# Attention in a fused kernel: maxima and scores alternate on TensorE, value products are stacked, the PSUM banks are dealt out anew

**Profiler page.** How to read it: one execution, slowest core, us unless ns; L and a number is a source line. 1 busy time by engine, 2 the same in 40 slices (tenths; PEclk the granted TensorE clock), 3 DMA queues, 4 the chain that set the end, 5 groups by cost and what they waited for, 6 DMA issues and landing times. The chain is left out here.

```text
span 1460.5 us, 25418 instructions
## 1 busy us (share of the span) xinstructions
PE 1176.1 (81%) x6215; PEld 480.1 (33%) x6215; DVE 1041.4 (71%) x2613; ACT 805.5 (55%) x1622; POOL 489.3 (34%) x549
## 2 busy tenths in 40 slices
PE   5978882679889988988988999889888850987882
PEld 4754441112233233333333323323332220433330
DVE  7357771679888889989989979979899321355553
ACT  2323331028767677767767768768677740443431
POOL 6324432011233243233233233143142241245453
PEclk9998886559999799999999979989899885899996
DMA  4000001341242232332232232332331003344340
GB/s 140 2 1 0 0 0 35 52 89 49 42 103 55 51 93 56 59 94 54 59 93 55 59 82 52 74 81 46 80 81 24 16 15 145 107 134 134 114 145 6
DMA packets 97935, 94.14 MB, mean 64 GB/s; under 512 B 18909, under 2 KB 89246, under 8 KB 97832
## 3 DMA queue, kind: packets, MB, share of 16 engines
q1 hardware_dynamic: 91032, 80.19, 22.9%
q0 software_dynamic: 5504, 12.73, 2.5%
q10 hardware_dynamic: 1296, 0.20, 0.1%
HBM read 50.83 MB, written 42.92 MB: 64 GB/s over the span
## 5 line engine op out<-in xcount | busy, mean ns | idle before, releaser
L1278 DVE TENSOR_REDUCE a_mx<-ps_x 128x1 f32<-128x512 f32 x1024 | 644.9, 681 | 112.9 <-PE ps_x L932 104.3
L1006 ACT ACTIVATE a_prob<-ps_s 128x512 f32<-128x512 f32 x1024 | 549.8, 598 | 194.8 <-PE ps_s L939 182.4
L932 PE MATMUL ps_x<-ks,a_qs 48*128 48x512 bf16 x1024 | 285.9, 418 | 96.0 <-DVE a_mx L1278 59.4
L953 PE MATMUL ps_o<-a_prob,vaug 128*32 128x512 f32 x2048 | 290.1, 640 | 0.2 <-ACT a_prob L1006 0.2
L939 PE MATMUL ps_s<-a_qs,ks 50*128 50x512 bf16 x1024 | 247.4, 399 | 12.4 <-ACT a_prob L1006 12.2
L932 PEld LDWEIGHTS ps_x<-ks,a_qs 48*128 48x128 bf16 x1024 | 73.1, 94 | 427.9 <-DVE a_mx L1278 257.2
L1131 POOL DMA_INDIRECT rows<-a_row,a_pos_i x64 | 64.4, 1006 | 176.6 <-DVE a_pos_i L1253 151.8
L1408 POOL DMA_INDIRECT out<-e_result,e_ids x76 | 75.0, 987 | 98.1 <-DVE e_result L1584 76.5
L1070 POOL TENSOR_TENSOR a_rstd<-a_vareps,a_neghalf 128x4 f32<-128x4 f32 x16 | 16.6, 1038 | 233.9 <-DVE a_vareps L1184 233.9
L939 PEld LDWEIGHTS ps_s<-a_qs,ks 50*128 50x128 bf16 x1024 | 77.7, 95 | 48.8 <-ACT a_prob L1006 36.8
L1462 PE MATMUL ps_f<-e_x_t,e_w 128*128 128x512 f32 x152 | 72.4, 620 | 6.6 <-DMA e_biases<-biases_all 6.4
(11 more groups left out here) (211 smaller groups left out, 1601.6 us busy)
## 6 DMA issues: line engine op xcount, KB each, us to landing
stacks<-a_parts SPq DMA_DIRECT2D x192, 128.0 KB, 2.4
a_qs<-stacks SPq DMA_DIRECT2D x64, 192.0 KB, 4.6
ks<-stacks SPq DMA_DIRECT2D x64, 192.0 KB, 5.0
e_rows<-rows SPq DMA_DIRECT2D x19, 520.0 KB, 3.8
e_w<-in_L_ffn_W SPq DMA_DIRECT2D x38, 256.0 KB, 3.8
rows<-e_padding SPq DMA_DIRECT2D x7, 520.0 KB, 3.0
out<-e_result,e_ids POOLq DMA_INDIRECT x76, 3.4
maxima<-a_mparts SPq DMA_DIRECT2D x64, 8.0 KB, 1.5
```

The costliest lines, as they stand in the source:

```text
L932: pe.matmul(ps_x[:, n % BANKS, :], qs[1 - r][own, pair, qt * P:(qt + 1) * P], ks[1 - r][own, pair, :], start=True, stop=True).then_inc(mx_ ...
L953: mm = pe.matmul(ps_o[32 * j:32 * j + VW, :], vaug[r][:, kt, 4 * g + j, :], prob[:, v % RING, j, :], start=(kt == 0), stop=(kt == T - 1))
L1006: act.activation(prob[:, (s // 2) % RING, u % 4, :], ps_s[:, u % BANKS, :], ACT.Exp, scale=SCALE).then_inc(exp_done, EXP_STEP)
L1278: dve.tensor_reduce(mx[:, half, col:col + 1], ps_x[:, n % BANKS, :], AX.X, ALU.max)\
```

**Starting point.**

- median of 3 runs: 1462.63 us
- profiled execution, its own time: 1462.24 us
- its span in the trace: 1460.5 us
- mean granted clock: 0.892
- TensorE matmuls busy: 1176.1 us (81%)
- VectorE busy: 1041.4 us (71%)
- ScalarE busy: 805.5 us (55%)
- GpSimd busy: 489.3 us (34%)

**Computes.**

```python
# x: [16, 512, 128] f32
x = x + memory_layer(layernorm(x), ...)          # chunked recurrence, 8 chunks of 64; not touched
h = layernorm(x)
q, k, v = (h @ Wq + bq), (h @ Wk + bk), (h @ Wv + bv)      # each to [B, 512, 16 heads, 8]
probs = softmax(einsum('bqhd,bkhd->bhqk', q, k) * 8 ** -0.5)
a = einsum('bhqk,bkhd->bqhd', probs, v).reshape(B, 512, 128) @ Wo + bo
t = layer_norm(h + a, ln1_g, ln1_b)
expert = floor(t @ router_w + router_b) mod 4
f = sum_e where(expert == e, relu(t @ W1[e] + b1[e]) @ W2[e] + b2[e], 0)
out = x + layer_norm(t + f, ln2_g, ln2_b)
```

**Patch.**

- TensorE alternates one maximum product and one score product; the maxima take the two heads of a pair in the other order.
- Scores have two PSUM banks for three; the small products have two for one, each with a semaphore of its own.
- The value products of quads 0 to 2 accumulate in one PSUM tile: each quad's values stand in other columns of the 32 of `vaug` (the rest are zero), its ones in column 24 + g. Heads are dealt to quads by stride, through Wq, Wk and their biases loaded in permuted pieces. Quad 3 is a tile by itself. So there are two copies, two sets of four transposes and two normalisations per sequence, for four of each; the value copy is four.
- The small products have other slots. The router's chain is one instruction per slot; its last steps and the scatter of rows come one step later.
- Each bf16 part of q and k is written to DRAM as it is ready, and GpSimd's work is ordered anew.

```diff
-    MISC = (("mx1", 1, 0), ("vg", 3, 2), ("v", 4, 1), ("o3", 5, -1), ("at", 7, -1), ("z", 9, 2), ("wo", 11, -1),
-            ("q", 13, 2), ("k", 15, 2), ("mx0", 19, 1), ("o0", 21, 0), ("o1", 23, 0), ("rk", 27, -1), ("o2", 29, 0))
-    MIDDLE = 18
+    MISC = (("vg", 1, 2), ("ob", 4, -1), ("mx1", 5, 0), ("v", 7, 1), ("at", 8, -1), ("z", 10, 2),
+            ("wo", 11, -1), ("q", 12, 2), ("k", 15, 2), ("mx0", 20, 1), ("oa", 28, 0), ("rk", 30, -1))
+    MIDDLE = 19
...
-        ps_s = ctx.enter_context(nc.psum_tensor("ps_s", [P, BANKS, S], F32))
+        ps_s = ctx.enter_context(nc.psum_tensor("ps_s", [P, SCORE_BANKS, S], F32))
...
-        ps_m = ctx.enter_context(nc.psum_tensor("ps_m", [P, S], F32))
+        ps_mm = ctx.enter_context(nc.psum_tensor("ps_m", [P, 2, S], F32))
...
+        def value_columns(padded, g):
+            return padded[:].rearrange("p t (g s) c -> p t g s c", g=QUADS)[:, :, g, :, HD * g:HD * (g + 1)]
+        def maxima_unit(n):
+            return n // (2 * T), n // 2 % T, 1 - n % 2
...
                 for j in range(4):
                     mm = pe.matmul(ps_o[32 * j:32 * j + VW, :], vaug[r][:, kt, 4 * g + j, :], prob[:, v % RING, j, :],
-                                   start=(kt == 0), stop=(kt == T - 1))
+                                   start=(v == first), stop=(v == last))
...
-                    if on(i, 1):
-                        for hh in range(2):
-                            maxima_of(i, r, 2 * s + hh)
...
-                        for hh in range(2):
-                            scores_of(i, r, 2 * s + hh, pair, kt)
+                    for n in (2 * s, 2 * s + 1):
+                        if on(i, 1):
+                            maxima_of(i, r, n)
+                        if on(i, 0):
+                            scores_of(i, r, n, pair, kt)
...
-                    for g, at, d in ((3, 3, -1), (0, 11, 0), (1, 19, 0), (2, 27, 0)):
+                    for n, at, d in ((1, 3, -1), (0, 27, 0)):
...
-                        act.activation(vaug[1 - r][:, :, :, 0:HD], ps_m[:].rearrange("p (t h d) -> p t h d", t=T, d=HD),
-                                       ACT.Copy).then_inc(misc_free, 1)
+                        for g in range(QUADS):
+                            moved = act.activation(value_columns(vaug[1 - r], g),
+                                                   bank(i, "v")[:].rearrange("p (m g d) -> p m g d", g=QUADS, d=HD)[:, :, g, :], ACT.Copy)
...
+                dve.tensor_tensor(attn[:].rearrange("p t (s g) d -> p (t s) g d", g=QUADS)[:, :, heads, :],
+                                  sums.rearrange("p m (g d) -> p m g d", d=HD)[:, :, heads, :],
+                                  rden[:].rearrange("p m (g a) -> p m g a", a=1).broadcast_to([P, T * QUADS, width, HD]),
+                                  ALU.mult).then_inc(misc_free[bank_of(i, name)], 1)
...
-                    pool.memset(vaug[r][:, :, :, head_w:head_w + 1], 1.0).then_inc(set_up, 1)
+                    for h in range(heads):
+                        one = 3 * head_w + h // 4 if h < 12 else 0
+                        pool.memset(vaug[r][:, :, h, one:one + 1], 1.0).then_inc(set_up, 1)
```

More of the change, by code:

```diff
@@ L658, in used, with bank_of, turn_of, present @@
         return uses_before(i, name) + 1
+    def bank_of(i, name):
+        base = uses_before(i if i.__class__ is int else LOOP_FROM, name)
+        return base % 2
+    def turn_of(i, name):
+        if i.__class__ is int:
+            return uses_before(i, name) // 2
+        base = uses_before(LOOP_FROM, MISC[0][0]) + [n for n, _, _ in MISC].index(name) - LOOP_FROM * len(MISC)
+        return i * (len(MISC) // 2) + base // 2
+    def present(i, name):
+        return i.__class__ is not int or valid(i, [d for n, _, d in MISC if n == name][0])
     def slot_of(name):
@@ L669, in wait, with freed @@
                 engine.sem_inc(sp_passed, 1)
+    def freed(engine, i, name):
+        if present(i, name):
+            wait(engine, misc_free[bank_of(i, name)], turn_of(i, name) + 1)
     def steps(engine, body):
@@ L810, in _, with spill @@
         def _(sp):
-            def spill(b, r):
+            def spill(b, r, part):
                 for side, order in enumerate((Q_PARTS, K_PARTS)):
                     for n in range(TERMS):
-                        sp.dma_start(stacks[r, side, :, n, :, :], parts[:, order[n], side, :]).then_inc(spilled, 16)
+                        if order[n] == part:
+                            sp.dma_start(stacks[r, side, :, n, :, :], parts[:, part, side, :]).then_inc(spilled, 16)
             def stack(r, half, landed):
@@ L848, in body @@
                 if on(i, 0):
+                    freed(sp, i, "mx1")
+                    spill_maxima(1)
                     shift(i, r, 1, sh1_in)
                 if on(i, 2):
+                    freed(sp, i, "k")
+                    spill(i + 2, r, 0)
+                    wait(sp, middle_done, i + 3)
+                    spill(i + 2, r, 1)
                     wait(sp, split_step, 2 * (i + 3))
-                    spill(i + 2, r)
+                    spill(i + 2, r, 2)
                 if on(i, 1):
-                    wait(sp, misc_free, used(i, "mx0"))
+                    freed(sp, i, "mx0")
                     spill_maxima(0)
@@ L893, in misc @@
                     else:
+                        freed(pe, i, "z")
                         mm = pe.matmul(ps_m[:], (wq if name == "q" else wk)[:], z_t[:], start=True, stop=True)
@@ L899, in misc @@
                 elif name[0] == "o":
-                    g = int(name[1])
-                    wait(pe, o_done, QUADS * (i - 1) + g + 1 if g == 3 else QUADS * i + g + 1)
+                    n = "ab".index(name[1])
+                    wait(pe, o_done, 2 * (i - n) + n + 1)
                     for t in tiles:
-                        mm = pe.transpose(ps_m[:, t], o_t[:, g % 2, t], ident[:])
+                        mm = pe.transpose(ps_m[:, t], o_t[:, n, t], ident[:])
                 elif name == "at":
+                    freed(pe, i, "ob")
                     for n, t in enumerate(tiles):
@@ L907, in misc @@
                 elif name == "wo":
+                    freed(pe, i, "at")
                     for t in tiles:
@@ L917, in misc, with bank_free @@
                 mm.then_inc(misc_full, 1)
-            def bank_free(done, b, n, step=1):
+            def bank_free(done, b, n, banks, step=1):
                 if n == 0:
                     wait(pe, done, b * (UNITS * step))
-                elif n >= BANKS:
-                    wait(pe, done, b * (UNITS * step) + (n + 1 - BANKS) * step)
+                elif n >= banks:
+                    wait(pe, done, b * (UNITS * step) + (n + 1 - banks) * step)
             def maxima_of(i, r, n):
-                pair, qt, hh = n // (2 * T), n // 2 % T, n % 2
+                pair, qt, hh = maxima_unit(n)
                 own = slice(HALF_ROWS * hh, HALF_ROWS * hh + HROWS)
-                bank_free(max_done, i + 1, n)
+                bank_free(max_done, i + 1, n, BANKS)
                 pe.matmul(ps_x[:, n % BANKS, :], qs[1 - r][own, pair, qt * P:(qt + 1) * P],
@@ L945, in values @@
                 wait(pe, exp_done, b * (UNITS * EXP_STEP) + (4 * v + 4) * EXP_STEP)
[L946 to L949, removed]
+                first, last = (0, STACKED * T - 1) if g < STACKED else (STACKED * T, QUADS * T - 1)
+                if v == first:
+                    wait(pe, o_done, 2 * b + (g == STACKED))
+                    if b.__class__ is int and b == 0 and v == 0:
+                        pe.wait_ge(bias_step, 2)
                 if v == 0:
-                    wait(pe, misc_free, used(b - 1, "v"))
+                    freed(pe, b - 1, "v")
                 for j in range(4):
                     mm = pe.matmul(ps_o[32 * j:32 * j + VW, :], vaug[r][:, kt, 4 * g + j, :], prob[:, v % RING, j, :],
-                                   start=(kt == 0), stop=(kt == T - 1))
+                                   start=(v == first), stop=(v == last))
                 mm.then_inc(pv_mm, 1)
@@ L1053, in _, with scatter @@
             pool.wait_ge(w_in, 16 * LOADS)
-            pool.wait_ge(bias_done, 1)
+            pool.wait_ge(bias_step, 2)
             def passed():
                 pool.sem_inc(pool_passed, 1)
+            def scatter(b):
+                pool.wait_ge(pos_done, b + 1)
+                pool.wait_ge(x2_done, b + 1)
+                passed()
+                for t in range(T):
+                    pool.indirect_dma_start(rows_dram, bass.IndirectOffsetOnAxis(ap=pos_i[:, t:t + 1], axis=0),
+                                            row[:, t, :], None).then_inc(scattered, 16)
             def body(i, r):
@@ L1091, in body @@
                                            ALU.add, ALU.mult).then_inc(tnorm_done, 1)
+                if on(i, -1):
+                    wait(pool, scattered, 16 * T * (i - 1))
+                    passed()
```

(77 more changed lines are left out.)

115 lines of the change are left out of this document (62 added, 53 removed).

**After the run.** Slower: a run takes 4.6% more time than it did.

The kernel after takes 1527.67 us, median of 10 runs (1519.14 to 1540.96), against 1471.05 us for the kernel before on the same chips (10 runs). The ratio is 1.0463, 95% interval 1.04 to 1.0525: slower by 4 to 5%, where 1438 us had been forecast.

What follows compares the result with a forecast made beforehand. VectorE was taken to bound the kernel, at 47.0 us a step. Gains of 0.75, 0.4 and 0.4 us, together 1.55 us over some 16 steps, make 25 us: 1438 us, range 1402 to 1476.

Steps and rivals of the forecast that it cites:

- What bounds the kernel: Attention part: VectorE bounds it, busy 47.0 us of a 53.7 us step, against 38.9 us of ScalarE.
- VectorE's saving: Normalisations on VectorE: four, 2.16 us a step, become a small pair and a larger one, 1.4 us; 0.75 us gained.
- The router chain: Router chain on VectorE: its dependent steps now lie between maxima, put at 0.4 us a step gained.
- The second bank of small products and the alternation: TensorE: these and fewer transposes give VectorE 0.4 us a step of its 3.5 us of waits for maxima.
- The strongest other side: Two score banks: ScalarE bridges 1.2 us; twelve small products costing 0.15 us each beyond gains give about 1480 us; slower 0.21.
- The start: Before the attention: spilling each part of q and k as it is ready saves a little; no size given.

**Why the prediction was wrong.**

The forecast was 1438 us, 25 us faster than the kernel before; the changed kernel took 1527.67 us, 4 to 5% slower.

**Main cause.** The change takes one of three score banks and at the same time puts seven of twelve small products into even slots, right behind the four value products of about 1.0 us. TensorE runs in program order, so with six of the seven it then gives no score for 1.6 to 2.2 us, while ScalarE has 1.08 us of scores in hand. ScalarE idles 0.9 to 2.0 us at five of the seven places and falls behind, TensorE has filled its two banks and stands at the next score until ScalarE has caught up, and the maxima behind that score reach VectorE late: in 500 us TensorE waits 134.5 us for exponents instead of 13.6, and VectorE 72.5 us for maxima instead of 31.8. Both halves were tried on the chip. With the third score bank given back (and one bank for the small products) the changed kernel took 1478.03 us instead of 1527.67 (1.0041 of the kernel before). With the small products moved one slot off the value products, and taken by VectorE at least one slot after they are made, it took 1472.09 us (0.9995). Either alone brings the time back; the stacked values and GpSimd's new order, which both kernels keep, are not needed to explain the loss. Two banks in the kernel before, whose small products lie in odd slots but for one, cost 1.7%.

Two limits to this. The third bank hardly shortens ScalarE's idle time (108.1 us of waits for scores in 500, against 111.6 with two); it ends TensorE's stands behind a late ScalarE (18.1 against 134.5). And the moved small products regained only a part in waits. As an estimate from those slots of twelve steps in which the full clock was granted, added up to one step, a step takes some 57 us in the changed kernel, 55 with the small products moved, 54 with the third bank, 53 in the kernel before. Whole steps at full clock agree: 54.4 us with the products moved, 54.2 with the third bank, 52.9 in the kernel before. The rest of what the moved products gave back came with a higher granted clock, 0.895 to 0.910 in ten runs against 0.869 to 0.891; why it was granted stays open.

The Trainium skill, Perfetto Trace Analysis, section "Optimization Strategy", says that the same gap repeating on the engine that should be saturated can mean too little SBUF or PSUM for the next tile. The trace agrees for VectorE, which bounds this kernel: its waits for maxima fell from 72.5 to 35.1 us in 500 when the third score bank came back. The section "Matmul Optimizations" of that page asks for the use of all eight PSUM banks. Both kernels use all eight, at 1471 and 1528 us, so their use alone decided nothing here.

**What bounds the kernel: right.** VectorE was named, at 47.0 us a step. In a step of 52.9 us at full clock it is busy for 49.1; the forecast's mean took in the thinner start and end of the attention.

**VectorE's saving: right in kind, a little too large.** 0.75 us a step was forecast for two normalisations instead of four. They take 0.447 + 0.558 + 0.251 + 0.291 = 1.55 us instead of 2.16, so 0.61 us less, and VectorE's whole step falls from 49.1 to about 48.6 us. The estimate of 1.4 us left 0.86 for the pair of three times the elements; that pair takes 1.01 us.

**The router chain: most likely the wrong sign.** 0.4 us a step was forecast as a gain from taking it apart. Before, the waits between the chain's own steps that the trace shows had cost VectorE 1.2 us in 500, so there was little to gain. But its first instruction came two slots earlier, ahead of GpSimd's product, and VectorE stands there 1.2 us a step. With three score banks, putting the chain back in slots 25 and 26 took 1478.03 us to 1460.17 (ratios 1.0041 and 0.9987 of the kernel before, intervals overlapping).

**The second bank of small products and the alternation: mostly wrong.** 0.4 us a step was forecast for both. The alternation alone did gain 0.6% (1459.22 us against 1472.46). What the second bank of small products gives was not measured alone. The bank that was taken for the second one of small products was booked as a risk and not as a cost; it was the largest term of all: with and without the third score bank the changed kernel differs by 50 us, some 3 us a step. That is the step that failed: the sum counted work that went and waits that would go, and had no term for the bank taken from between TensorE and ScalarE.

**The strongest other side: right place, half of the mechanism, far too small.** The forecast's case for a slower kernel named this place, two scores of 1.2 us against a stretch of value and small products, at 0.15 us each for twelve products and 1480 us, with a chance of 0.21 for slower. Its sum does not come out: twelve times 0.15 us over 16 steps are 29 us, so 1467 us against the forecast of 1438, or 1491 us if they are meant beyond the gains. And it looked at ScalarE waiting for scores, which rose only from 101.4 to 111.6 us in 500; TensorE waiting for ScalarE, and VectorE behind it, was not in it, and that is where the time went. A step grew by 5.0 us. The stretch itself could be read ahead: the profile before has 290.1 us for 256 groups of value products, 1.1 us every second slot, and the diff put small products right behind them.

**The start: right in kind.** From the first small product of the attention to its first maximum product it was 36.8 us (227.7 to 264.5) and is 29.3 us (226.6 to 255.9); the wait for the stacks fell from 23.6 to 17.9 us. That is 7.5 us, once. It fits the writing of each part of q and k when it is ready; no run has that alone.

**What stays open.** Why the clock is higher with the small products moved is not known. With the time brought back in either way, the saved 0.5 us of VectorE a step (some 8 us in all) still does not show beyond the noise. The wait for GpSimd, 1.2 us a step, more than eats it, and in the kernel with moved small products two banks go on costing; a kernel with all three put right was not run.

**What to carry to other kernels.**

Between an in-order producer and its consumer look at both sides. What the consumer has in hand is set against the longest stretch in which the producer makes something else: 2.1 us of TensorE against two exponents of 1.08 us together is a bubble, and a break in the stretch shortens it. How far the producer can run on while the consumer is behind is set by the banks: the third one ended that standing here (134.5 to 18.1 us in 500), though not the bubble. When a bank is moved from one use to another, give the use that loses it a term in the sum. When two kernels come out at the same time, compare steps at the same granted clock too. When work is dealt to slots, keep products out of slots that are already long, and keep a taker on the bounding engine at least one slot behind the maker; check both for every entry, since mending one can break the other.

**What was not expected of the hardware.**

The order of the products hardly mattered to TensorE itself: undisturbed, two maxima and two scores take 0.53 to 0.54 us, as pairs or alternating, although all four together show 1.6 us of matmul (0.38 to 0.39 us each).

How dear it is to make a product in the slot in which VectorE takes it. Four such products set apart from their takers are the difference between 1531.74 and 1472.09 us with the small products in odd slots. With seven such products on a single bank the kernel before went to 1870.66 us, 28% slower, with no work added. ScalarE takes its small products in the slot in which they are made in both kernels; in the kernel before it waits 10 us in 500 for them.

The granted clock differed between kernels that do the same work. With the small products moved it was 0.895 to 0.910 in all ten runs, against 0.869 to 0.891 for the changed kernel. In the kernel that was 28% slower it was 0.76 on average, against 0.892 for the kernel before, with TensorE busy for 77% of the span instead of 81%; how much of the 28% the clock itself made was not separated.
